# Cross-attention reordered into cycles of 1,024 keys, with fixed banks for the projections

## What was changed

Each pair but the last runs in four cycles of 1,024 keys, or four halves. A cycle is: scores of halves 0 and 1, first projection, scores of half 2, second projection, scores of half 3, then the weighted sums of all four halves in one run. Half 0 uses banks 2 and 3, the other three use banks 0 and 1 in turn; both projections of a cycle write banks 2 and 6. PR has four slots instead of three. A value projection is drained by VectorE and ScalarE, one side each. The jobs are reordered into pairs for the cycles. The next pair's row maximum and the queries of the pair after it are computed ahead of a pair's last weighted run, and its first two halves are seeded during that run. The last pair keeps the old order in a function of its own (last_pair, left out here).

```diff
-        score_bank = lambda t, hf: 2 * ((t + hf) % 2)
-        low_bank = lambda t: ps[:, 5 if t % NC == 0 else score_bank(t, 0), :]
-        pr_slot = lambda t, hf: 2 if hf else t % 2
+        half_bank = lambda i: 2 if i == 0 else 0
+        last_bank = lambda i: 2 * ((i // 2 + i + 1) % 2)
+        low_bank = ps[:, 2, :]
+        slot_of = lambda H: H % 4
...
-        JOBS = [("V", 4), ("K", 1, 2), ("V", 5), ("K", 1, 3), ("V", 6), ("V", 7), ("K", 2, 0), ("K", 2, 1),
-                ("K", 2, 2), ("K", 2, 3), ("K", 3, 0), ("V", 8), ("K", 3, 1), ("V", 9), ("V", 10), ("V", 11)]
+        HALVES = 2 * NC
+        CYCLES = NC // 2
+        chunk_of = lambda i: i // 4 + 4 * (i % 4 // 2)
+        JOBS = [(("V", 4), ("K", 1, 2)), (("V", 5), ("K", 1, 3)), (("V", 6), ("K", 2, 0)), (("V", 7), ("K", 2, 1)),
+                (("K", 2, 2), ("K", 2, 3)), (("V", 8), ("K", 3, 0)), (("V", 9), ("K", 3, 1)), (("V", 10), ("V", 11))]
+        ROUNDS = [(4 * u, 4 * u + 1, None, 4 * u + 2, 4 * u + 3) for u in range(CYCLES - 1)] + [(12, 13, 14, 15, None)]
+        MIDDLE = {"K": 6, "V": 12}
...
 # TensorE
+            def open_pair(p):
+                if p + 1 < PAIRS:
...
+                    project_q((p + 1) % 2)
+                pe.wait_ge(m_diag, p + 1)
+                row_max()
...
+                    def job_of_cycle(n, middle):
+                        job = job_at(C, final, n)
...
+                        if n == 0:
+                            pe.wait_ge(p_ready, H + 1)
+                            if u == 0 and p > 1:
+                                pe.wait_ge(x_added, p - 1)
+                            elif C and job_before(C, final):
+                                wait_drained(pe, it, job_before(C, final), 1)
                         else:
+                            for side in range(2):
+                                wait_drained(pe, it, job_at(C, final, 0), side)
+                        project(job, low_bank, psB, middle)
...
+                        project_out(pi, psX)
+                    next_guess(rounds[0])
+                    scores_of(0)
+                    scores_of(1)
+                    next_guess(rounds[1])
+                    job_of_cycle(0, lambda: next_guess(rounds[2]))
+                    scores_of(2)
+                    next_guess(rounds[3])
+                    job_of_cycle(1, lambda: None)
+                    scores_of(3)
+                    next_guess(rounds[4])
+                    if u == CYCLES - 1:
+                        open_pair(p + 1)
...
+                    for i in range(4):
+                        pe.wait_ge(p_ready, H + i + 1)
+                        weighted_sum(p, 4 * u + i)
+                    if u == 0 and p:
+                        pe.wait_ge(fold_done, p)
+                        row_sums(False)
...
 # ScalarE
+                    renew_hi()
+                    weights(H, half_bank(0))
+                    weights(H + 1, half_bank(1))
+                    seed_first(2)
+                    drain(0)
+                    weights(H + 2, half_bank(2))
+                    seed_first(3)
+                    if u == CYCLES - 1:
                         act.wait_ge(m_ready, p + 2)
+                        act.wait_ge(seeded, H + 4)
+                        act.wait_ge(seeded_h1, 2 * (CYCLES * p + u) + 2)
                         max_diagonals()
+                    drain(1)
+                    weights(H + 3, half_bank(3))
+                    if u == CYCLES - 1:
...
+                        first_seeds(p + 1)
+                    else:
+                        wait_drained(act, it, job_at(C, final, 1) or job_at(C, final, 0), 0)
+                        seed(half_bank(0), NM[:, :, :])
+                        act.wait_ge(p_ready, H + 4)
+                        seed(half_bank(1), NM[:, :, :])
...
 # VectorE
+                    if u == 0:
+                        if p:
+                            take_over(p)
+                        if p > 1:
+                            add_rows((p - 2) // NC, p - 2, psX)
+                    take(rounds[0])
+                    renew_lo()
+                    if u == 1 and p:
+                        copy_l(p)
+                    take(rounds[1])
+                    seed_second(2)
+                    take(rounds[2])
+                    drain_of(0)
+                    take(rounds[3])
+                    if u == CYCLES - 1:
+                        negate_max(p + 1)
+                    seed_second(3)
+                    drain_of(1)
...
+                    take(rounds[4])
+                    if u == 1 and p:
+                        invert_l(p)
+                    if u == 2 and p:
+                        divide(p)
+                    if u == CYCLES - 1:
+                        if not final:
+                            split_q(pi, p + 2)
+                        copy_max(p + 1)
```

## The computation

```python
# x: (4, 256, 256), context: (4, 4096, 192), 16 heads of 64
def xattn(x, context, Wq, Wk, Wv, Wo, bo):
    q = (x @ Wq).reshape(b, n, h, d).transpose(0, 2, 1, 3)
    k = (context @ Wk).reshape(b, -1, h, d).transpose(0, 2, 1, 3)
    v = (context @ Wv).reshape(b, -1, h, d).transpose(0, 2, 1, 3)
    attn = softmax(einsum('bhid,bhjd->bhij', q, k) * d ** -0.5)
    out = einsum('bhij,bhjd->bhid', attn, v)
    return out.transpose(0, 2, 1, 3).reshape(b, n, h * d) @ Wo + bo

x = x + xattn(layernorm(x), ctx, ...)   # the stage that the change touches
x = x + linear_attention(layernorm(x), ...)
x = x + expert_ffn(layernorm(x), ...)
```

## Where the time went without the edit

| | |
|---|---|
| time, median of 3 runs (range) | 2097.81 us (2093.56 to 2100.71) |
| span of the profiled execution | 2100.8 us |
| TensorE matmul busy | 2014.9 us (96%) |
| VectorE, ScalarE, GpSimd busy | 1546.6, 1237.6, 1440.1 us (74%, 59%, 69%) |
| waits of TensorE between 200 and 1700 us, in total | 4.8 us for VectorE's maxima, 1.7 us for a copy, 0.5 us for seeds and exponentials |
| one pair in the chain of waits, from row maximum to row maximum | 1000.24 to 1052.59 us |
| guess inside a projection, in the chain | 0.23 us |
| K projection, V projection, in the chain | 2.07, 2.15 us |
| exponential of a half, maximum of a guess (mean) | 1020, 1219 ns |
| seed of one bank on VectorE, of two banks on ScalarE (mean) | 690, 1026 ns |
| GpSimd's addition of a half (mean) | 2399 ns |

### Its profile

One profiled execution on the slowest core, in us unless ns is written; L12 is line 12 of the kernel. 1 busy time (PEld: TensorE's weight loads), 2 busy tenths in 40 slices (PEclk: granted clock), 3 DMA queues, 4 the chain that ended last, 5 costly groups with the idle time before them and its releaser, 6 DMA issues.

```text
span 2100.8 us, 47654 instructions
## 1 busy us (share of the span) xinstructions
PE 2014.9 (96%) x19694; PEld 1489.8 (71%) x19694; DVE 1546.6 (74%) x1999; ACT 1237.6 (59%) x1581; POOL 1440.1 (69%) x686
## 2 busy tenths in 40 slices
PE   6999999999999999999999999999999997779998
PEld 5777777777777777777777777777777743335466
DVE  6677777877777778777777787777777727887757
ACT  5666667766666677666666776666666662111333
POOL 3777777777777777777777777777777756633227
PEclk9999999999999999999999999999999997889999
DMA  6301011201010112010101120101010110113222
GB/s 173 87 12 29 14 44 29 64 14 29 14 29 14 44 29 64 14 29 14 29 14 44 29 64 14 29 14 29 14 29 4 50 36 5 71 37 89 76 62 70
DMA packets 46180, 81.95 MB, mean 39 GB/s; under 512 B 7152, under 2 KB 29168, under 8 KB 45584
## 3 DMA queue, kind: packets, MB, share of 16 engines
q1 hardware_dynamic: 45968, 78.90, 14.0%
HBM read 73.83 MB, written 5.05 MB: 38 GB/s over the span
## 4 chain that ended last, share of the span: by engine, by line
PE 81%; DVE 11%; issue 4%; POOL 2%; ACT 1%; DMA 0%; SPq 0%; POOLq 0%; DVEq 0%; ACTq 0%
PE ps L507 19%; PE ps L499 16%; PE ps L473 12%; PE ps L462 11%; PE ps L491 7%; PE ps L670 6%; DVE amx L1305 4%; DVE Otn L1327 2%; PE ps L453 1%; DVE V L1290 1%; PE ps L522 1%; PE ps L650 1%; POOL qm L1770 1%; PE ps L557 1%; DVE KL L1286 1%
## 5 line engine op out<-in xcount | busy, mean ns | idle before, releaser
L1833 POOL TENSOR_TENSOR acc<-acc,PR 128x1024 f32<-128x1024 f32 x480 | 1151.4, 2399 | 349.7 <-ACT PR L1176 310.3
L1305 DVE TENSOR_REDUCE amx<-ps 128x2 f32<-128x1024 f32 x512 | 623.7, 1219 | 192.1 <-PE ps L491 186.6
L1176 ACT ACTIVATE PR<-ps 128x1024 f32<-128x1024 f32 x512 | 518.9, 1020 | 208.9 <-PE ps L499 195.2
L507 PE MATMUL ps<-PR,V 128*64 128x256 f32 x4096 | 500.8, 386 | 0.3 <-ACT PR L1176 0.2
L507 PEld LDWEIGHTS ps<-PR,V 128*64 128x64 f32 x4096 | 271.6, 137 | 164.7 <-issue 27.2
L1027 ACT ACTIVATE ps<-NM 128x1024 f32<-128x1024 f32 x231 | 236.7, 1026 | 203.2 <-DVE V L1290 176.4
L473 PE MATMUL ps<-wv,C 64*128 64x256 f32 x4608 | 315.8, 281 | 1.3
L473 PEld LDWEIGHTS ps<-wv,C 64*128 64x128 f32 x4608 | 305.5, 187 | 12.1 <-issue 4.4
L499 PE MATMUL ps<-qh,KH 64*128 64x256 f32 x2048 | 310.7, 297 | 0.8 <-ACT ps L1027 0.7
L462 PE MATMUL ps<-C,wk 64*128 64x512 f32 x2304 | 305.8, 392 | 2.6 <-DVE wk L1557 1.6
L499 PE MATMUL ps<-ql,KH 64*128 64x256 f32 x2048 | 292.7, 279 | 0.0
(11 more groups left out here) (202 smaller groups left out, 1921.8 us busy)
## 6 DMA issues: line engine op xcount, KB each, us to landing
wk<-wk_split SPq DMA_DIRECT2D x60, 192.0 KB, 3.3
wv<-wv_split SPq DMA_DIRECT2D x30, 384.0 KB, 4.8
bc<-wm_rows SPq DMA_DIRECT2D x32, 256.0 KB, 4.3
we<-in_we SPq DMA_DIRECT2D x10, 768.0 KB, 4.5
craw<-in_ctx SPq DMA_DIRECT2D x28, 256.0 KB, 4.2
wq<-in_wq SPq DMA_DIRECT2D x32, 128.0 KB, 2.9
wo<-in_wo SPq DMA_DIRECT2D x64, 64.0 KB, 2.2
craw<-in_ctx SPq DMA_DIRECT2D x28, 128.0 KB, 4.3
```

The lines of the kernel that those rows point to most:

```text
L507: mm = pe.matmul(psO[half(h), :], V[:, c * KT + 2 * hf + k, hd * DH:hd * DH + DH], PR[:, slot, h, k, :], start=(first and hf == 0 and k == ...
L1176: act.activation(PR[:, pr_slot(t, hf), :, :, :].rearrange("p h k n -> p (h k n)"), ps[:, bank:bank + 2, :].rearrange("p h n -> p (h n)"), ...
L1305: dve.tensor_reduce(amx[:, :, t, c], first_max(n) if pair == 0 else psG, AX.X, ALU.max).then_inc(g_max, 1)
L1833: pool.tensor_tensor(flat(acc[:, :, :, :]), flat(acc[:, :, :, :]), flat(PR[:, pr_slot(t, hf), :, :, :]), ALU.add).then_inc(acc_done, 1)
```

## Measured

Run time went up by 2.3%.

The changed kernel takes 2146.4 us (2145.03 to 2147.04), the kernel before 2099.25 us in the same runs: a ratio of 1.0228, 95% interval 1.0213 to 1.0243, so 47 us slower. The forecast was 2088 us, with a slight lean to faster.

The account below looks back on a forecast made before the run. TensorE was taken to bound the whole attention stage; 35 to 43 us saved against waits of 37 and 16 us, plus 0.1 to 0.4 us in some cycles, were said to nearly cancel: 2088 us, 2057 to 2122.

Parts of the forecast that it names:

- The saving: TensorE's tile-form changes in attention: four visits fewer in each of 31 pairs, 0.28 to 0.35 us each, 35 to 43 us off.
- the 0.19 us of the forecast: Scores behind a weighted run: a group of twelve takes 0.90 us there against 0.71 elsewhere.
- The first: First projection of a cycle waits for the first half's exponential to free its bank: about 0.3 us in 124 cycles, 37 us.
- The second: Second of two key projections waits for two copies and a subtraction: some 1 us in 16 cycles, 16 us.
- the closing of the sum: Loss and gain nearly cancel; a small gain expected, since some new waits fall where the old order waited too.
- a small gain as the likeliest case: Whole kernel: 2088 us; chance 0.50 of faster by over 0.3%, 0.15 of within 0.3%.
- The third term: VectorE's seeds, context split and negated maximum ahead of the last seed may add 0.1 to 0.4 us to some cycles.
- The strongest way to the other side: First exponential's wait in every cycle plus VectorE's late seeds, 0.6 us per cycle: 2115 us; slower by over 0.3%, chance 0.35.
- the small waits ahead of weighted runs: TensorE's small waits for row-maximum blocks ahead of weighted runs may vanish too; no size given.

## Afterwards

### Why the prediction was wrong

The forecast was a near balance that leaned to a gain, 2088 us; measured were 2146.4 against 2099.25 us. "With half the maxima" below means that VectorE takes the maximum of each guess over 256 of its 512 keys.

**The saving was forecast about rightly.** Half as many changes of TensorE between its 64-row and 64-column tile forms should save 35 to 43 us. Per pair the weighted sums fell by 0.60 us and the scores by 0.55, 36 us net in 31 pairs. The parts are sized otherwise than forecast. The run itself has a fixed 0.16 us (four halves in one run take 3.60 us, two runs of two 2 x 1.88), where the forecast had at most 0.07 for it. The scores behind a run take 0.10 us more than others by their starts (0.81 against 0.71); the 0.19 us of the forecast came from the chain of waits. So the total held partly by luck. The Trainium skill, TensorEngine Tiling (Array Packing), Key Properties, says that changing the tiling mode drains TensorE; by that rule each visit has a fixed cost whatever its length, and these traces agree, with 0.25 to 0.28 us for a visit between a guess and a projection.

**The main cause is that the projections of a cycle wait for their banks.** The first projection writes bank 2, which ScalarE's exponential of the first half still reads; the second writes the banks that the first filled, and waits until they are drained. Both waits were forecast, and at nearly the right size. The first was put at 0.3 us per cycle, 37 us; it is 0.28 us in three of four cycles (0.51 us from guess to projection against 0.23) and 31 us in all. The second, where both projections are of keys, was put at 1 us in 16 cycles; it is 1.26 us (1.49 against 0.23) in twelve cycles and 0.33 us in three, 16 us in all. With one exponential in two instructions and weighted sums in the gap between the key projections the kernel took 2123.1 us, 23 us less; the first wait is shortened by that, from 31 to 13 us, and not gone. With half the maxima these two waits are 42 and 20 us, and the same two edits were worth 61 us: 2055.9 against 2116.8 us. The new order is then ahead of the old one with half the maxima, 2055.9 against 2066.8 us, so that there the two waits make the whole loss, and the new order without them is a gain. With the maxima whole they are shown for 23 of 46 us; the other half comes back only when VectorE has less to do. Other banks for the projections, which would take the waits away without touching the exponential, were not tried. The Trainium skill, TensorEngine Tiling (Array Packing), PSUM Bottleneck, says that tiling speeds up TensorE but not the emptying of PSUM. Here the drains last 0.59 and 0.69 us in both kernels and the second projection waits for them; no run compares tiled with untiled matmuls.

**The step that failed is the closing of the sum.** The forecast set 35 to 43 us of gain against 37 + 16 us of loss and "0.1 to 0.4 us in some cycles", which already gives a slower kernel. It then took a small gain as the likeliest case, because some of these waits would fall where the old order waited too. The old order had no such waits: its guess ahead of a projection took 0.23 us, against 0.51 and 1.49 us after the change. The loss is 46 us with VectorE's maxima whole and 50 us with half of them left out.

**The third term was mis-sized.** VectorE's order was put at 0.1 to 0.4 us in some cycles. It costs 0.37 us in the last cycle of every pair (0.60 us behind the last guess, against 0.23), since a maximum of 1.23 us comes ahead of the drain of the values, which is 11 us in 31 pairs. The first cycle's scores take 1.65 us for 24 against 1.49, because VectorE first empties the output and adds rows and the guess behind them waits for its maximum, 5 us. Projections run 0.07 us longer on average, 17 us in all. Which wait that is was not found, but it is not work of TensorE's own: with half the maxima and the two waits taken away they take 17.30 us per pair, less than the 17.46 us of the kernel before. So waits that were put at "some cycles" came to some 33 us.

**The strongest way to the other side was the right one, and too small.** The first exponential's wait and VectorE's late seeds in every cycle were put at 2115 us. The cycle with two key projections belonged in that sum.

**A reading that held in part:** the small waits ahead of weighted runs would vanish. The guess ahead of a run took 0.42 us twice and 0.32 us once in a pair and takes 0.35 us now; without any wait it takes 0.32.

**How much of the loss is VectorE's** was tested apart. With half the maxima the kernel before gained 34 us and the changed one 30. VectorE limits both orders alike, so its maxima are not the cause of the difference. But with all of them to take, the waits that are taken away come back in part (23 us gained instead of 61). Moving a guess and a subtraction to other places on top of the two edits gave nothing: 2135.9 us, slower than the 2123.1 us without these moves. What stays open is whether another order of VectorE's work alone would set the 61 us free; that was not tried.

### What to carry to other kernels

When work is merged to save a fixed cost on the busiest engine, list which bank or buffer each following instruction overwrites, who still reads it, and how long the work between lasts: here 0.25 us of wait per cycle ate most of a saving of 0.29 us, and one unlucky pair of jobs added 1.3 us. Believe the sum when its terms are at hand: a general hope that waits overlap is not a term. And when a mend gives less than its wait, relieve the next engine by leaving work out, to see whether the wait was misread or only handed on; do the same to the kernel before, or the relief itself is taken for a finding.

### What the runs showed of the hardware that was not expected

- A TensorE that is 96% busy can still hang on VectorE: with half of each maximum left out (1.22 to 0.69 us) the kernel before fell from 2100.4 to 2066.8 us, though the waits listed for VectorE's maxima in attention sum to only 4.8 us. Most of the rest are pauses shorter than the modelled end of a matmul, which show only in the starts of successive rows: from start to start guesses took 0.31 us less per pair, projections 0.40 and scores 0.17.
- A long run of matmuls is also cover. With the merged run split in two of four cycles, the tile changes cost 0.25 to 0.28 us each time, and the kernel lost 81 us in 62 cycles, 1.3 us each: 0.4 us behind the last exponential of the cycle, and 0.9 to 1.0 us behind VectorE's work, 4.3 us in the cycle looked at, that 3.6 us of weighted sums had mostly hidden, while the next wait for the first exponential shrank by 0.17 us.
- An exponential of 128x1024 takes 1.03 us and two of 128x512 take 1.09 us together, so that the bank is free 0.5 us sooner for 0.06 us.
